# Constant matmuls moved into the first projections and the first row maxima of a two-layer transformer kernel

**Trace summary.** How to read it: one execution, slowest core, us unless ns; L and a number is a source line. 1 busy time by engine, 2 the same in 40 slices (tenths; PEclk the granted TensorE clock), 3 DMA queues, 4 the chain that set the end, 5 groups by cost and what they waited for, 6 DMA issues and landing times.

```text
span 260.6 us, 4225 instructions
## 1 busy us (share of the span) xinstructions
PE 231.4 (89%) x1637; PEld 177.1 (68%) x1637; DVE 166.5 (64%) x341; ACT 138.8 (53%) x291; POOL 41.9 (16%) x33
## 2 busy tenths in 40 slices
PE   3989977998788699997899999889999899999994
PEld 3487741444422368785579878765898798989994
DVE  1559768675479757796971896969257879440122
ACT  1245700572284154458778554887776955665420
POOL 7510057700140000300002330000037000000000
PEclk9998575579555756999999999999999999999999
DMA  5903760260000000000000000000000000000000
GB/s 160 412 3 100 203 183 2 39 284 3 2 1 3 0 0 0 3 2 0 4 0 3 0 20 4 2 0 3 0 3 0 24 0 0 3 21 3 0 3 20
DMA packets 5745, 9.83 MB, mean 38 GB/s; under 512 B 790, under 2 KB 4958, under 8 KB 5470
## 3 DMA queue, kind: packets, MB, share of 16 engines
q1 hardware_dynamic: 5726, 9.56, 11.4%
HBM read 5.84 MB, written 0.52 MB: 24 GB/s over the span
## 4 chain that ended last, share of the span: by engine, by line
PE 59%; DVE 24%; ACT 9%; issue 3%; POOL 1%; DMA 1%; SPq 0%; DVEq 0%; ACTq 0%; POOLq 0%
PE PB L589 17%; DVE nmax L1002 6%; PE PB L455 6%; PE PB L569 5%; DVE weighted L1074 5%; DVE weighted L1087 5%; PE PB L428 5%; PE PB L571 4%; PE PB L570 4%; ACT hT L850 4%; PE PB L473 3%; PE PB L414 2%; ACT pT L782 2%; PE PB L513 2%; PE PB L483 1%
## 5 line engine op out<-in xcount | busy, mean ns | idle before, releaser
L850 ACT ACTIVATE hT<-PB,early_in 128x256 f32<-128x256 f32 x128 | 51.0, 473 | 31.1 <-PE PB L571 30.7
L589 PE MATMUL PB<-w,hT 128*128 128x128 f32 x512 | 63.1, 276 | 0.2 <-ACT hT L850 0.2
L589 PEld LDWEIGHTS PB<-w,hT 128*128 128x128 f32 x512 | 60.2, 192 | 0.8 <-ACT hT L850 0.4
L1002 DVE TENSOR_REDUCE nmax<-PB 128x1 f32<-128x512 f32 x64 | 40.5, 683 | 13.9 <-PE PB L455 13.1
L782 ACT ACTIVATE pT<-PB 128x512 f32<-128x512 f32 x64 | 35.1, 595 | 17.1 <-PE PB L473 16.8
L569 PE MATMUL PB<-x2h,w1h 128*128 128x256 f32 x128 | 42.0, 328 | 2.1 <-ACT hT L850 1.8
L570 PE MATMUL PB<-x2l,w1h 128*128 128x256 f32 x128 | 36.7, 287 | 0.0
L571 PE MATMUL PB<-x2h,w1l 128*128 128x256 f32 x128 | 36.6, 286 | 0.0
L1138 DVE SCALAR_TENSOR_TENSOR xT<-PB,comb,xT 128x128 f32<-128x128 f32 x48 | 14.6, 345 | 30.4 <-PE PB L589 30.1
L569 PEld LDWEIGHTS PB<-x2h,w1h 128*128 128x128 f32 x128 | 25.1, 196 | 6.7 <-ACT hT L850 3.9
L570 PEld LDWEIGHTS PB<-x2l,w1h 128*128 128x128 f32 x128 | 25.1, 196 | 0.3
(11 more groups left out here) (143 smaller groups left out, 292.8 us busy)
## 6 DMA issues: line engine op xcount, KB each, us to landing
pT<-in_w SPq DMA_DIRECT2D x1, 2048.0 KB, 10.3
w<-in_w SPq DMA_DIRECT2D x1, 2048.0 KB
hT<-parts SPq DMA_DIRECT2D x12, 128.0 KB, 2.4
qst<-parts SPq DMA_DIRECT2D x6, 128.0 KB, 2.4
kst<-parts SPq DMA_DIRECT2D x6, 128.0 KB, 2.4
late_in<-in_late SPq DMA_DIRECT2D x1, 718.0 KB, 6.4
xT<-in_xT SPq DMA_DIRECT2D x2, 256.0 KB, 4.2
out<-xT SPq DMA_DIRECT2D x4, 128.0 KB, 1.8
```

What stands on the lines that cost most here:

```text
L589: last = mm(PB[:, OUTB[e], t * P:(t + 1) * P], hT[:, k % RING, f, t * P:(t + 1) * P], w2[:, e, f, :], start=(f == 0), stop=(f == FT - 1))
L850: go(hT[:, k % RING, f, :], PB[:, HIDB + f // 2, (f % 2) * UT:(f % 2 + 1) * UT], ACT.Gelu_apprx_tanh, bias=early_in[:, EARLY["b1"]][:, e * ...
L1002: v_.tensor_reduce(nmax[:, u, i, h:h + 1], PB[:, MAXB + n % 2, :], AX.X, ALU.max, negate=True).then_inc(s["smax_red"], 1)
```

**Old kernel.**

| what | value |
|---|---|
| median of 3 runs | 262.76 us (261.49 to 264.31) |
| the profiled execution's own time | 262.57 us |
| its span in the profile | 260.6 us |
| mean granted TensorE clock | 0.88 |
| PE, DVE, ACT busy | 231.4 us (89%), 166.5 us (64%), 138.8 us (53%) |
| L1002 nmax, mean of one | 683 ns |
| L782 pT, mean of one | 595 ns |

**Computes.**

```python
xn = _layernorm(xe, norm_w, norm_b)
m = d // 2 ** e
xm = xn[..., :m]
qs.append(jnp.einsum('bnm,dm->bnd', xm, q_w[:, :m]) + q_b)
ks_.append(jnp.einsum('bnm,dm->bnd', xm, k_w[:, :m]) + k_b)
vs.append(jnp.einsum('bnm,dm->bnd', xm, v_w[:, :m]) + v_b)
...
attn = jnp.einsum('bhqd,bhkd->bhqk', q, k) * scale
attn = jax.nn.softmax(attn, axis=-1)
attn_out = jnp.einsum('bhqk,bhkd->bhqd', attn, v)
```

**Change tried.** Eight constant matmuls are put around the key projection of sequence 0 (four ahead of it, four behind), the eight behind the last projection become twelve, and two are put behind each of the eight heads of unit 0's row maxima, into the PSUM bank `PROBB + 1`, which the probabilities use later.

```diff
             project(0, "q", 0)
+            fill(SMALL, 4)
             project(0, "k", 1)
+            fill(SMALL, 4)
             pe.wait_ge(s["sdemk_ok"], 1)
...
             project(1, "v", 6)
-            fill(SMALL, 8)
+            fill(SMALL, 12)
...
             for h in range(GROUP + 1):
                 max_scores(0, h)
+                fill(PROBB + 1, 2)
...
             for h in range(GROUP + 1, H0):
                 max_scores(0, h)
+                fill(PROBB + 1, 2)
```

**After the run.** New time over old: 0.9954, so close to no change.

The changed kernel takes 261.79 us (median of 21 runs, 259.96 to 266.92) against 262.76 us before (21 runs beside them): a ratio of 0.9954, 95% interval 0.9932 to 0.9976, half a per cent faster. These two stand for the shorter executions of the changed kernel (17 of all 37 have a span of 257.6 to 258.7 us): the 2.4 us between them and the trace of the kernel before is more than the 1.0 us between the two medians.

What follows compares the result with a forecast made beforehand. TensorE and its clock were taken to bound 19 to 60 us. Gains of 1 to 1.5 us before the maxima, about 0.3 in them and 1.5 in the probabilities summed to about -3 us: 259.8 us, 8 in 10 between 256.5 and 265.0.

Steps and rivals of the forecast that it cites:

- the start of the maxima: Row maxima after the projections: clock held for part of the projections, so the maxima start earlier, 1 to 1.5 us gained.
- up to 5 us were counted on: Projections: 48 records that took 11.89 us would take 6 to 7 us at full clock, 5 us less.
- the place where the clock falls: Projections: TensorE at full speed at 23 us, falling to half in the 25th microsecond.
- TensorE heads the chain of waits from 19 to 60 us: From 19 to 60 us TensorE leads the waits and its clock decides how long that takes.
- 0.3 us of gain: Row maxima: VectorE's 0.70 us reduction sets the pace, the constants cost little, about 0.3 us gained.
- 1.5 us of gain from the higher clock: Probabilities: four rounds, 1.7 us at half clock against 1.2 us for two exponentials; 1.5 us or so if clock holds.
- Behind 60 us nothing changes but the start: Everything after 60 us: only its starting time shifts, no further gain or loss.
- The strongest way to slower: Before and among maxima: clock falls at 24 us, stays half; constants cost 3.7 and about 2.5 us; 269 us; slower 0.20.

Runs made afterwards that it cites:

- These two: Two further traces of the whole changed kernel, no edit, each with a span of 258.2 us; their runs measured 259.98 and 260.08 us.

**Why the change gained half a per cent and not one.**

The change has three parts: sixteen constant matmuls among the row maxima, eight around the first key projection, four more behind the last projection. The kernel went from 262.76 to 261.79 us, ratio 0.9954 (0.9932 to 0.9976), where 259.8 us was forecast.

**The main cause.** The constants among the maxima keep TensorE at 2.4 GHz through the maxima and the probabilities, whose stage goes from 11.79 us at a mean granted clock of 0.62 to 9.78 us at 1.00. That is a gain of 2.0 us, and it is in all six traces of kernels that have these constants (9.77 to 9.78 us). The whole change without them takes 264.53 us beside 264.49 us of the kernel before, and its trace has that stage at 11.86 us and a clock of 0.61. So the gain in this stage is shown. In whole times it isn't clear of the spread: these constants alone gave 261.97 us against 262.93 us, a ratio of 0.9974 (0.9933 to 1.0015). Against the 2.0 us stand the constants ahead of the maxima, which in no trace brought the first maximum closer to the first projection than the kernel before had it in its trace.

**The step that failed: the start of the maxima.** The forecast had twelve constants behind the last projection run at full clock, 2.9 us, and the first maximum 1 to 1.5 us earlier. In four traces with those and with the eight around the key projection the last twelve took 5.15 to 5.42 us, all or nearly all of it at half clock. In one of them, with a span of 258.2 us, the eight did what they were to do: the clock fell 9.7 us behind the first projection and not 4.9 us behind it (29.56 - 19.84 and 24.20 - 19.28 us), and the projections took 9.20 us instead of 11.89 us, 2.69 us less, where up to 5 us were counted on. But the eight cost 1.09 + 1.09 us (1.9 us in the forecast), and the twelve 5.36 us where eight had cost 3.56 us. The sum is 2.18 + 1.80 - 2.69 = +1.29 us, and the first maximum starts 16.57 us behind the first projection, not 15.29 us.

**What was read as fixed was one draw.** The forecast took the place where the clock falls, the 25th microsecond, from one trace, as if the program set it. Two more traces of the same code up to the first maximum (only the maxima's constants were added behind it) needed 16.75 and 17.80 us for this stretch, since the clock fell 2.9 and 1.7 us behind the first projection, not 4.9 us. With the whole change the stretch was 16.53, 16.57 and, in the profiled execution with a span of 263.7 us, 22.41 us, with the fall 2.3 us behind the first projection; the same code ahead of the maxima in another kernel gave 17.83 us. The Trainium skill, "TensorE: Matmul & The Clock Gate", Part 1, says of the period over which the monitor looks that it "doesn't reset when your kernel starts", so that the point of transition depends on where in it the first matmul lands. The traces agree in that the point moves, between 2.3 and 9.7 us for one program; that this is the reason, no run here shows.

**What held.** That TensorE heads the chain of waits from 19 to 60 us was too broad: in the kernel before, VectorE's steps hold most of it from 35 to 45 us. For that stage the forecast itself had VectorE set the pace, and it did: a reduction took 0.62 us (eight in 4.93 us) with the constants running beside them, and the stage stayed at 11.31 us against 11.39 us, where 0.3 us of gain was forecast. Of the sixteen constants only the last two stand on the chain, 0.45 us ahead of the first probabilities. In the probabilities the forecast had 1.5 us of gain from the higher clock, and 2.0 us came; four rounds of 1.7 us brought down to 1.2 us, which were its own terms, give 2.0 us. The pace after the change is not that of the exponentials, as assumed: half of the chain there is VectorE's reductions for the next unit's maxima, eight in 2.50 + 2.52 us. The two limits lie close together, 1.25 us for two reductions and 1.2 us for two exponentials, so the size comes out alike.

**What was overlooked.** "Behind 60 us nothing changes but the start" was wrong. From the first value product to the first expert the kernel before took 36.87 us at a mean clock of 0.65, the changed one 34.36, 34.38 and 34.82 us in its three traces, at 0.73 to 0.75: the clock's next fall comes 9.4 to 9.8 us behind the first value product there, and 7.4 us behind it before. That is 2 to 2.5 us, but its size hangs on where the fall lands: with the maxima's constants alone the stretch took 34.69 us in one trace and 36.12 us in the other, without the eight around the key projection 36.59 us, and without the maxima's constants 36.84 us. So every trace with the maxima's constants is shorter here than the two without them, by as little as 0.3 us. It is luck, too, that the shorter executions of the changed kernel, 260 us, come near the forecast of 259.8 us: the start lost 1.3 us where 1 to 1.5 us were to be gained, and a stretch put at nothing gave 2.5 us.

**The rival.** The strongest way to slower was a clock that falls at 24 us and stays at half through the maxima, 269 us. It came in part: in the execution with the fall 2.3 us behind the first projection the first maximum started 7.1 us later than before, but the clock came back before the first reduction, the probabilities gained their 2.0 us, and the span was 263.7 us. The 3.7 us that it put on the twelve constants ahead of the maxima is not twelve times 0.45 us, which is 5.4 us; it comes out with the eight at full clock (1.9 us) and four at half (1.8 us). In the execution named, the eight took 3.28 us and the twelve 5.42 us.

Left open: whether the twelve constants ahead of the maxima help or cost on average. In three of the four traces with the eight around the key projection the clock fell 8.0 to 9.7 us behind the first projection and the projections took 9.20 to 10.44 us, in the fourth it fell at 2.3 us and they took 13.91 us; in the four traces without the eight it fell at 1.7 to 4.9 us and they took 11.89 to 14.29 us. So the eight mostly held the clock longer, but what that saved is of the size of what they cost, 2.2 to 3.3 us. Side by side, the whole change took 260.08 us and the maxima's constants alone 261.97 us, but the ratios to the kernel before, 0.9933 (0.9895 to 0.9972) and 0.9974 (0.9933 to 1.0015), overlap.

**What to carry to other kernels.**

Matmuls that compute nothing were worth their time here where TensorE waits for another engine anyhow and dense work follows: sixteen of them fitted into the gaps of the maxima, and what follows ran at the clock that they kept. Ahead of work for which TensorE is itself the limit they are paid in full, 0.45 us each where the clock had fallen, and have to earn that back. A place where the clock falls is not a property of the program that one trace can show: read several traces of the same code before a gain is built on it.

**What the runs showed of the hardware.**

- The clock fell while TensorE was busy without a gap. In the kernel before it fell in the 25th microsecond, in the projections, 4.9 us behind the first of them with PE busy 1.00 in each full microsecond in between; in a trace of the changed kernel in the 30th, in the same stage, after 9.7 us without idle time. The Trainium skill, "TensorE: Matmul & The Clock Gate", Part 1, names the 1.2 GHz state "Idle/cold" in its table of the two states. The measurement decides here: what went before both falls was projections with 16 to 128 input channels, and in the changed kernel eight constants, back to back.
- The clock came back during the constants behind the last projection, or with the first maxima, in every trace with constants among the maxima, and it then stayed up through the maxima and the probabilities. Without them it came back there too, at 34.4 us in the kernel before, and fell again in the 38th microsecond, among the maxima.
- Identical code from the first projection to the first maximum took 15.29, 16.75 and 17.80 us in three traces, with mean granted clocks of 0.67, 0.59 and 0.55.
